# Two graph layers on one core: second half in one block, heads multiplied ahead and added at the accumulators

### What does this kernel compute?

```python
def reference(x, adj, ...):
    h = jnp.maximum(_layernorm(x), 0.0)
    x = x + _L0_gnn_ref(h, adj, ...)       # one graph attention layer, elu(softmax-like w @ h)
    h = jnp.maximum(_layernorm(x), 0.0)
    return x + _L1_gnn_ref(h, adj, adj, ...)

def _gat_head(h, node_adj, edge_adj, W, a):
    hW = h @ W
    hp = (node_adj > 0).astype(hW.dtype) @ hW
    hm = (node_adj < 0).astype(hW.dtype) @ hW
    e_plus = leaky_relu(concatenate([hp, hm], axis=1) @ a)[:, 0]
    ...
    att = softmax(where(edge_adj > 0, e_plus[None, :], NEG_INF) ..., axis=1)
    return att * edge_adj @ hW

# _L1_gnn_ref; the diagonal is taken out of both adjacencies
node_support = node_adj_norm @ h
edge_output = _gru_cell(node_support, h, edge_Wih, ...)
edge_support = (_gat_head(head 0) + _gat_head(head 1) + _gat_head(head 2)) / 3
node_output = _gru_cell(edge_support, h, node_Wih, ...)
return de[:, None] * edge_output + dn[:, None] * node_output
```

### Which lines change?

The second, third and fourth block become one. Nodes are multiplied by the three heads' matrices ahead of the aggregation (`mixed`), so the accumulators hold what `mix` made later, and `drain` adds the three heads into one tile before the store. The transposed nodes are made once, at the end of the first block, and stored. Half of the exponent sums run inside the aggregation. The loads of the last stage go into freed columns of the mask during the aggregation. In the first block the row factors of the first 1024 columns are spread by TensorE, and normalisation runs in two halves on two engines.

```diff
@@ first block: normalisation, row factors, transposed nodes
-                sp.wait_ge(h_done, NG)
+                sp.wait_ge(r_wide, 1)
                 sp.wait_ge(wa_done, 1)
-                factors(0)
                 factors(1)
...
+                        for q in range(2 * (c - C4), 2 * (c - C4) + 2):
+                            sp.wait_ge(ht_copied, q + 1)
+                            sp.dma_start(h1t_d[:, q * CW:(q + 1) * CW], h1t[:, q % 2, :]).then_inc(ht_stored[q % 2], 16)
...
-                    for k in range(Q):
+                    for k in range(2):
                         t = q * Q + k
-                        act.activation(h0[:, q % 2, k, :], xs[:, t, :], ACT.Relu, bias=shift[:, t:t + 1],
-                                       scale=rstd[:, t:t + 1]).then_inc(h0_ready, 1)
+                        act.activation(h0[:, q % 2, k, :], xs[:, t, :], ACT.Identity, bias=shift[:, t:t + 1],
+                                       scale=rstd[:, t:t + 1]).then_inc(h0_act, 1)
...
+                    for k in range(2, Q):
+                        t = q * Q + k
+                        v.tensor_scalar(h0[:, q % 2, k, :], xs[:, t, :], mean[:, t:t + 1], rstd[:, t:t + 1],
+                                        ALU.subtract, ALU.mult).then_inc(h0_dve, 1)
...
-                pe.transpose(bank[7][0:T, 0:P], rcol[:, :], ident[:, :]).then_inc(r_turned, 1)
+                for t in range(Q2):
+                    last = pe.matmul(bank[6 + t // Q][:, t % Q * P:(t % Q + 1) * P], rcol[:, t:t + 1].to_broadcast([P, P]),
+                                     ident[:, :], start=True, stop=True)
+                last.then_inc(r_wide, 1)
+                pe.transpose(bank[0][0:T, 0:P], rcol[:, :], ident[:, :]).then_inc(r_turned, 1)
...
-                scores(C - 1)
+                    if c == C - 1:
+                        scores(c)
+                    for q in range(2 * (c - C4), 2 * (c - C4) + 2):
+                        pe.wait_ge(hb_in[q % 2], 16 * (q // 2 + 1))
+                        if q >= 2:
+                            pe.wait_ge(ht_copied, q - 1)
+                        for k in range(Q):
+                            last = pe.transpose(bank[1 + q % 2][:, k * P:(k + 1) * P], xg[:, q % 2 * Q + k, :], ident[:, :])
+                        last.then_inc(ht_turned, 1)
@@ TensorE: products with the heads' matrices, exponent sums
+                def mixed(j):
...
+                    pe.matmul(banks[:, 4 + j % 4, 0:H * F], hv[:, q % 2, k * P:(k + 1) * P], gw,
+                              start=True, stop=True).then_inc(wh_done, 1)
...
+                for j in range(T):
+                    if j < T // 2:
+                        exponents(0, 2 * j)
+                        exponents(0, 2 * j + 1)
+                    mixed(j)
...
                 for n in range(NU):
                     c, r = divmod(n, G2)
+                    if 1 <= n <= 4:
...
+                        for j in range((n - 1) * G2, n * G2):
+                            exponents(1, j)
@@ ScalarE and VectorE: scaling and splitting (xh)
-                            for j in range(q * Q, (q + 1) * Q):
-                                act.activation(xh[:, k, j, 0, 0:F], hg[:, j, :], ACT.Identity,
-                                               scale=g_all[:, k, j:j + 1]).then_inc(hi_ready, 1)
+                    act.activation(xh[:, :, j, 0, 0:F], full[:, j % 4, :, :], ACT.Copy).then_inc(hi_ready, 1)
...
+                    v.tensor_tensor(full[:, j % 4, :, :], banks[:, 4 + j % 4, 0:H * F].rearrange("p (k f) -> p k f", f=F),
+                                    g_all[:, :, j:j + 1].to_broadcast([P, H, F]), ALU.mult).then_inc(full_dve, 1)
...
+                    v.tensor_tensor(xh[:, :, j, 1, 0:F], full[:, j % 4, :, :], xh[:, :, j, 0, 0:F], ALU.subtract)\
+                        .then_inc(lo_ready, 1)
@@ drain
-                            v.tensor_tensor(att[:, it % 2, :, :], a[:, it, :, 0:F],
-                                            rden[:, it, :].unsqueeze(2).to_broadcast([P, H, F]),
-                                            ALU.mult).then_inc(att_ready, 1)
+                            if k == 0:
...
+                                v.tensor_scalar(to, a[:, it, k, 0:F], one, None, ALU.mult).then_inc(summed, 1)
+                            else:
+                                v.wait_ge(summed, 2 * (c * Q + tiles[0]) + (k - 1) * len(tiles) + i + 1)
+                                v.scalar_tensor_tensor(to, a[:, it, k, 0:F], one, to, ALU.mult, ALU.add)\
+                                    .then_inc(summed if k < H - 1 else att_ready, 1)
@@ loads of the last stage
+                    if c == 2:
+                        sp.wait_ge(m_done, 2 * 2 * G2)
+                        for q in range(2):
+                            hidden(q)
+                            support(q)
+                        for k, weight in enumerate((e_wih_t, e_whh_t, n_wih_t, n_whh_t)):
+                            sp.dma_start(wt[k], weight.rearrange("p (g f) -> p g f", f=F)).then_inc(loaded[k], 16)
+                        for q in range(2):
+                            residual(q)
+                            features(q)
+
                 def load(q):
...
+                    sp.wait_ge(turned2, q - 1)
+                    features(q)
+                    sp.wait_ge(i_done, 2 * (q - 2) + 1)
+                    support(q)
+                    sp.wait_ge(y_ready, q - 1)
+                    residual(q)
+                    sp.wait_ge(i_done, 2 * (q - 1))
+                    sp.wait_ge(sum_ready, q - 1)
+                    hidden(q)
@@ last stage, TensorE
-                    for n in range(1 + H):
...
+                    for k in range(Q):
+                        last = pe.transpose(p_t[s][:, k * P:(k + 1) * P], ag[s][:, k, :], ident[:, :])
...
-                    for h in range(H):
-                        last = pe.matmul(p_s[:, :], gw[:, h, :], a_t[:, q % 2, h, :], start=h == 0, stop=h == H - 1)
-                    last.then_inc(mixed, 1)
```

More of the change, by code:

```diff
@@ L356, in _, with moments @@
                 step = Steps(v, steps)
[L358 to L359 removed]
+                def moments(rows):
                     even, odd = (stats[:, rows, k:k + 3] for k in (0, 3))
@@ new lines, in graph_layers, with on_act, acts, room @@
+        with ExitStack() as back:
+            JG = Q
+            G2 = T // JG
+            NU = C * G2
+            HF1 = H * F1
+            JA = (3, 3, 2)
+            AS, VS = sum(JA), H * JG - sum(JA)
+            HP = P // 2
+            G = 4
+            rounds = C // G
+            with ExitStack() as f_scope:
+                xh = sb("xh", [P, H, T, 2, F1], F16, f_scope)
+                m16 = sb("m16c", [P, 2, JG, CW], U16, f_scope)
+                uw = sb("uw", [P, H, JG, CW], BF16, f_scope)
+                nrow = sb("nrow", [P, 2, H, Q, P], BF16, f_scope)
+                att = sb("att", [P, 2, F], F32, f_scope)
+                pw_w = sb("pw_w", [P, T, 32], BF16, f_scope)
+                rden = sb("rden6", [P, Q, H], F32, f_scope)
+            hv = m16[:, 1, :, :].rearrange("p j i -> p (j i)").bitcast(F32).rearrange("p (s i) -> p s i", s=2)
+            gw = uw[:, 2, :, :].rearrange("p j i -> p (j i)").bitcast(F32)[:, 0:H * F]
+            full = uw[:, 0:2, :, :].rearrange("p s j i -> p (s j i)").bitcast(F32)[:, 0:4 * H * F]\
+                .rearrange("p (s k f) -> p s k f", k=H, f=F)
+            def on_act(j):
+                return j % 3 == 2
+            def acts(j):
+                return (j + 1) // 3
+            spare = nrow[:, 1, :, :, :].rearrange("p h t i -> p (h t i)")
+            rsi = spare[:, 0:2 * CW].bitcast(I32)
+            rt = spare[:, 2 * CW:3 * CW]
+            with ExitStack() as g_scope:
+                n_t = sb("n_t", [P, 2, CW], F32, g_scope)
+                rg = sb("rg", [P, 2, CW], F32, g_scope)
+                zg = sb("zg", [P, 2, 2, CW], F32, g_scope)
+                new = sb("new", [P, 2, 2, CW], F32, g_scope)
+                cell = sb("cell", [P, 2, 2, CW], F32, g_scope)
+                y_t = sb("y_t", [P, 2, CW], F32, g_scope)
+                y = sb("y", [P, 2, Q, F], F32, g_scope)
+                brz = sb("brz", [P, 2, 2], F32, g_scope)
+            def room(col, at, n):
+                return mask[:, at:at + n, col * CW:(col + 1) * CW].bitcast(F32)
+            wt = [room(0, 3 * k, 3) for k in range(4)]
+            bias = room(0, 12, 1)
+            bi = bias[:, 0, 0:6].rearrange("p (k g) -> p k g", g=3)
+            bh = bias[:, 0, 6:12].rearrange("p (k g) -> p k g", g=3)
+            ag, h_t, s_t, xg = ([room(1, at + 4 * k, 4) for k in range(2)] for at in (0, 8, 16, 24))
+            banks = ps("gbanks", [P, 8, 512], back)
+            acc = [banks[:, 4 * k:4 * k + 4, :] for k in range(2)]
+            p_r = [banks[:, 4 * k, :] for k in range(rounds)]
+            p_t = [banks[:, k, :] for k in range(2)]
```

(218 more changed lines are left out.)

595 lines of the change are left out of this document (194 added, 401 removed).

### Where does the old version spend its time?

The page is one execution under the profiler, slowest core; times in us unless marked ns, Lnnn a source line. Parts: engine busy times, 40 slices in busy tenths (PEclk is TensorE's granted clock), DMA queues, the critical chain, the costliest instruction groups (busy, mean ns, idle before and its releaser), DMA issues. The chain is left out here.

```text
span 973.0 us, 22008 instructions
## 1 busy us (share of the span) xinstructions
PE 876.5 (90%) x9529; PEld 735.3 (76%) x9529; DVE 700.8 (72%) x1261; ACT 621.3 (64%) x943; POOL 52.9 (5%) x79
## 2 busy tenths in 40 slices
PE   3389999999999999736999999999999994799996
PEld 3389999999984454316999999999999994444442
DVE  6377898889873000398999999999999993155555
ACT  4377677777852000296989898988989893334342
POOL 1523221000000000000000000000000001000000
PEclk9789999999999999877999999999999997799998
DMA  9699999960011000200010102010101002623420
GB/s 140 74 124 104 104 113 135 116 106 23 23 44 44 28 27 22 79 21 34 2 51 3 51 2 51 3 51 7 46 19 34 21 17 62 196 75 97 131 94 25
DMA packets 87552, 58.36 MB, mean 60 GB/s; under 512 B 8552, under 2 KB 83872, under 8 KB 87456
## 3 DMA queue, kind: packets, MB, share of 16 engines
q0 software_dynamic: 33920, 16.79, 21.0%
q1 hardware_dynamic: 53536, 40.18, 14.6%
HBM read 92.56 MB, written 14.72 MB: 110 GB/s over the span
## 5 line engine op out<-in xcount | busy, mean ns | idle before, releaser
L862 PE MATMUL hacc<-xh,uw 128*128 128x129 f16 x6144 | 367.5, 221 | 23.2 <-ACT uw L783 22.9
L862 PEld LDWEIGHTS hacc<-xh,uw 128*128 128x128 bf16 x6144 | 360.0, 98 | 31.1 <-ACT uw L783 27.4
L783 ACT ACTIVATE uw<-uw,kb 128x512 int16<-128x512 bf16 x512 | 327.7, 710 | 45.4 <-DVE uw L809 34.3
L610 PE MATMUL bank<-hx,w 128*128 128x129 f32 x2048 | 232.4, 277 | 16.5 <-DVE w L507 16.4
L610 PEld LDWEIGHTS bank<-hx,w 128*128 128x128 f32 x2048 | 231.4, 193 | 17.6 <-issue 15.5
L809 DVE TENSOR_TENSOR uw<-m16c,nrow 128x2048 bf16<-128x2048 uint16 x192 | 234.1, 1219 | 5.7 <-DMA nrow<-row_d 2.8
L507 DVE SCALAR_TENSOR_TENSOR w<-rel,scal,mask 128x1024 f32<-128x1024 f32 x128 | 162.6, 1280 | 44.4 <-ACT rel L326 26.2
L326 ACT ACTIVATE rel<-rrow,scal 128x1024 f32<-128x1024 f32 x128 | 156.2, 1237 | 52.7 <-DVE w L507 40.3
L617 PE MATMUL bank<-mask,h 128*128 128x512 fp8e4 x512 | 111.1, 379 | 0.0
L617 PEld LDWEIGHTS bank<-mask,h 128*128 128x128 f16 x512 | 50.2, 98 | 59.5
L818 DVE TENSOR_SCALAR uw<-uw,kb 128x512 int16<-128x512 bf16 x256 | 84.2, 350 | 4.5
(11 more groups left out here) (138 smaller groups left out, 511.1 us busy)
## 6 DMA issues: line engine op xcount, KB each, us to landing
mask<-in_adj_t POOLq DMA_DIRECT2D x64, 256.0 KB, 39.3
att_d<-att SPq DMA_DIRECT2D x64, 96.0 KB, 2.2
ag<-att_d SPq DMA_DIRECT2D x8, 768.0 KB, 6.6
hg<-h_d SPq DMA_DIRECT2D x16, 256.0 KB, 4.9
nrow<-row_d SPq DMA_DIRECT2D x8, 384.0 KB, 3.8
xs<-in_x SPq DMA_DIRECT2D x8, 256.0 KB, 4.3
rrow<-r_d SPq DMA_DIRECT2D x4, 512.0 KB, 10.3
xg<-in_x SPq DMA_DIRECT2D x4, 512.0 KB, 7.8
```

What stands on the lines that cost most here:

```text
L610: last = pe.matmul(acc[c % 2][it // PER][:, at:at + F1], w[:, k % SLW, it * P:(it + 1) * P], hx[:, j, 0:F1], start=j == 0 and it % PER == ...
L783: act.activation(uw[:, k, jt, :].bitcast(I16), uw[:, k, jt, :], ACT.Relu, bias=kb[:, k, j:j + 1]).then_inc(va_done, 1)
L862: last = pe.matmul(acc[c % 2][:, it, k * F1:(k + 1) * F1], uw[:, k, jt, it * P:(it + 1) * P], xh[:, k, j, part, :], start=j == 0 and k == ...
```

### How long did it take before?

| | us |
|---|---|
| median of 3 runs (lowest to highest) | 976.77 (975.47 to 978.71) |
| the profiled execution, its span | 974.9, 973.0 |
| TensorE, VectorE, ScalarE busy in the span | 876.5, 700.8, 621.3 |
| 40 to 45 us: TensorE, VectorE busy; granted clock | 0.00, 0.00; 0.50 |
| 60 to 100 us: TensorE, VectorE busy; granted clock | 40.00, 28.75; 1.00 |
| 310 to 340 us (sums): TensorE, VectorE busy; clock | 30.00, 0.00; 1.00 |
| 430 to 440 us: TensorE, VectorE, ScalarE busy; clock | 0.00, 10.00, 7.75; 0.50 |
| 600 to 800 us (aggregation): TensorE, VectorE busy; clock | 199.83, 196.67; 1.00 |
| 800 to 860 us: TensorE, VectorE busy; clock | 42.02, 21.16; 0.83 |
| 900 to 920 us (GRU cells): TensorE, VectorE busy; clock | 19.09, 11.85; 1.00 |

### Faster or slower?

New time over old: 0.9862, so faster.

The changed kernel took 963.05 us (median of 4 runs, 960.97 to 967.0) against 976.84 before: a ratio of 0.9862, 95% interval 0.9826 to 0.9899. It is faster by 13.8 us, where 37 were forecast. Its profiled execution took 967.0 us (span 965.3), the longest of the four, so its stages add up to only 7.7 us less than before's.

A forecast was written before the change was run, and what follows sets the result against it. Matmuls were taken to bound the kernel in long stretches until the graph part ends, with waits between; -12 + 5 - 3 + 10 - 20 - 17 = -37 gave about 939 us, 8 in 10 between 921 and 957.

The forecast's parts named there:

- Copies of the row factors by TensorE instead of a trip through memory, -12 at the start: Start: TensorE copies take about 2.5 us instead of 12.4 behind memory; shorter head of normalisation gives another 2; minus 12.
- 32 more transposes ahead of the scores, +5: Middle, ahead of the scores: 32 more transposes of the nodes add about 5 us.
- The products with the heads' matrices run beside VectorE and ScalarE work that stays near 30 us, -3: Middle: new products run beside the other engines' work, and the wait at the block's edge goes; minus 3 us.
- The products at half the clock: Slower ending, chance 0.03: products take 42 us for 32, exponent sums some 55 instead of 30; groups stay 16; 981 us.
- Second half of the exponent sums moved into the aggregation, +7: Aggregation, both engines full: the exponent sums moved there add about 7 us on TensorE.
- Longer drains, in which VectorE reads the accumulators and now adds the three heads, +3: Aggregation: drains of 12 small operations instead of four of 0.55 us add about 3 us.
- Nodes, supports and weights loaded ahead of the seam, -20: Seam: with these loaded ahead, the candidate gate starts near 819.5 us instead of 839.3; minus 20.
- The last stage, -17, with 14.5 us a group as the hidden state's load stands behind the residual's: Last stage: less TensorE work leaves 11.6 us a group, load order makes it some 14.5 instead of 16; minus 17.

### Why was the prediction wrong?

The forecast was 939 us (921 to 957); the kernel took 963.05. The direction was right and the size was not: 13.8 us faster instead of 37. Its terms, one by one, by the stages of the two profiled executions (their difference is only 7.7 us, as the changed one's took 4 us more than its median and the other 2 us less):

- *Copies of the row factors by TensorE instead of a trip through memory, -12 at the start*: the first use came at 38.52 instead of 48.84 us, -10.3. Right. In the five kernels with one or two further edits, none of them in the first block, it came at 35.2 to 37.1.
- *32 more transposes ahead of the scores, +5*: the stage grew by 1.4 us. The term was too large, and by luck it offset 3.6 us of the misses below.
- *The products with the heads' matrices run beside VectorE and ScalarE work that stays near 30 us, -3*: this is the step that failed most. The stretch from the scores to the first aggregation matmul grew by 13.4 us. The prediction let TensorE's products hide beside the other engines' work. But in TensorE's program half of the exponent sums stand between the first 16 products: 1.39 us for each of these tiles, while VectorE needs 0.78 (2.34 us for three tiles when the sums are gone). Two runs take the stretch apart: moving the last load of nodes ahead of the store of the rows, behind which it stood in SyncE's queue, brought 56.8 us to 51.3, and leaving out these sums as well brought it to 42.1, under the 43.3 of before. So 5.4 us belong to the late load and 9.3 to the sums between the products; 1.7 of the miss are not taken apart. The Trainium skill, "TensorE: Matmul & The Clock Gate", Part 3, says of matmuls that they are strictly first in, first out. The rows of this trace agree: sums at 411.63 us, product at 412.18, sums at 413.02, in the order of the program.
- *The products at half the clock*, the way in which it was to end slower: only the first ones and the last ones were. The first two tiles took 2.55 us each instead of 1.39, and the last four products, after a wait of 6.64 us, ran at half speed in part. From 407 to 424 us the granted clock was 1.00.
- *Second half of the exponent sums moved into the aggregation, +7*: without them the aggregation was 7.5 us shorter. Right.
- *Longer drains, in which VectorE reads the accumulators and now adds the three heads, +3*: this term was mis-sized. VectorE takes 1.56 us for the six narrow operations of a pair of tiles, where two wide ones took 0.94. 14 pairs are drained inside the stretch, so this comes to 8.7 us of the 9.5 that the aggregation still had over before once the sums were out; the other 0.8 lies ahead of the first drain. Nothing hid it, as VectorE was busy 196.7 of 200 us before and after. With two of three operations left out a pair took 0.52 us, and the aggregation fell by 14.5 us, 14 times the difference. The Trainium skill, "VectorE: DVE Perf Modes", section on the TRN2 errata, gives (N+151)/0.96 ns for a float32 tensor-tensor add of N columns, from which 557 ns for 384 columns is an estimate. The wide operation of before, a tensor-tensor product of 384 columns with a mean of 550 ns, agrees. The narrow ones, which are other operations, have means of 342 and 345 ns.
- *Nodes, supports and weights loaded ahead of the seam, -20*: the candidate gate started 7.0 us behind the last denominators instead of 25.6, -18.6. Right.
- *The last stage, -17, with 14.5 us a group as the hidden state's load stands behind the residual's*: the mechanism was right and the size was not, as the stage gave only 10.7. From candidate gate to candidate gate, three of the six groups that waited took 14.5 to 14.7 us, but the other three 16.2, 16.2 and 16.7. There the granted clock fell after the wait: pairs of matmuls took up to 1.94 us in place of 1.02. What these three took beyond 14.5 us comes to 5.6 of the 6.3 us missed. The step left out the clock.

Together the misses come to 29 us of the profiles: 16.4 in the products, 7.0 in the aggregation, 6.3 in the last stage, 3.1 at the start and the seam, less the 3.6 of the transposes.

Main cause of the outcome: the waits removed at the start and at the seam (10.3 and 18.6 us) were given back by TensorE's longer program ahead of the aggregation (13.4) and by sums and drains in an aggregation where VectorE was already full (17.0). The work saved in the last stage was worth 36.5 us there (133.66 to 97.2) but showed 10.7, because the hidden state's load stood behind the residual's. With these two loads exchanged and nothing else, a group took 11.17 us and the kernel 938.04 us, 25 less than the changed kernel. That the result of that exchange equals the forecast of 939 is chance: its other stages still miss their terms.

Open: the first layer and sums took 353.4 to 358.1 us in profiles of kernels that don't differ there; why wasn't tried.

### What carries over to other kernels?

Work moved to an engine that looks idle is paid in that engine's program order: cost the sequence of its instructions per tile, not the sum of its work, and place the new instruction where the consumer needs it. In a stretch where an engine is busy 98% every added small operation counts in full (here 14.6 us of operations left out brought 14.5 us), and one wide operation split into three narrow ones costs more than its columns (1.56 us for a pair of tiles instead of 0.94). In a queue that issues loads and stores in order, look for each load at the wait that stands ahead of it: here two waits that the loads didn't need cost 25 us of the whole and 5.4 us of a stage.

### What did the runs show of the hardware?

A wait of 3 us on TensorE can cost more than itself, and not each time. In the changed kernel the gate at 865.85 us, after a wait of 3.10, went on with pairs of matmuls of 1.10 and then 1.02 us; the granted clock of 865 to 870 us was 1.00. The gate at 880.35 us, after a wait of 3.09, was followed by pairs of 1.91 and 1.73 us, near the 1.2 GHz level, before 1.02 came back; the granted clock of 880 to 886 us was 0.72. Three of its six waits ended in this way, and three or four of six in each of the four other kernels that kept this order of loads. The length of the wait doesn't tell them apart: 2.84 to 3.59 us with the fall, 2.94 to 3.62 without. With the load moved ahead the waits are gone and the clock stayed 1.00 from 862 to 918 us. This exchange brought 25.8 us in a stage where the six waits sum to 19.2; the time at the lower clock is part of the rest.
